# Fused attention and expert layer: the gate/up product in plain fp32, the short down parts in pairs, deeper rings

## Chip, cores, metric

The kernel runs on one core of one Trainium2 chip. The metric is device microseconds of one execution, as a median of several; smaller is better.

## What is computed

For 1024 tokens of width 256, the layer normalizes x, runs a retention-style attention with 8 heads in chunks, and adds a mixture of experts: 64 experts of width 176, six chosen for each token, beside a shared expert. Cut to the expert part that matters here:

```python
scores = softmax(x @ gate_w.T)
topk_w, topk_ids = top_k(scores, 6)            # normalized into comb[token, expert]
gu = einsum('th,efh->tef', x, w_gate_up)       # 64 experts, 2*176 columns
g, u = gu[..., :176], gu[..., 176:]
act = silu(g) * u * comb[:, :, None]
routed = einsum('tef,ehf->th', act, w_down)
out = x + attention(xn) + routed + shared(xn)
```

## The kernel before, in words

**Stages.** The first 50 us normalize x, route the tokens, compute q, k and v, and build for each expert a list of at most 128 tokens. Then come 65 tiles, one for each expert and one extra for the expert whose list was too long. After them come the shared expert and the attention by chunks of 128 tokens, while GpSimd sums the six expert rows of each token.

**A tile** is one expert on up to 128 tokens. GpSimd gathers the tokens' rows from a table in HBM by an indirect DMA (`gather`, L465). TensorE transposes the rows (`trans_x`, L1158, two transposes of 128 columns), ScalarE copies the result out of PSUM as the rounded high part xT (L580) and VectorE subtracts to get the low part (`x_low`, L839). ScalarE rounds the 704 gate/up columns of the expert's weights (`split_w`, L574) and VectorE takes the low part of them (`w_low`, L834). TensorE then does six reduced-precision (float32r) matmuls of 352 columns (`gate_up`, L1172): three passes over the two halves of the 256 inputs. ScalarE applies silu (L586), VectorE multiplies by the up half and the token's weight (L826), TensorE transposes the 176 activations (`trans_act`, L1182, two transposes), ScalarE copies them out (L592). The down product (`down`) is one fp32 matmul over 128 rows (L1200) and one over the 48 rows that remain (L1201), both of 256 columns, into one PSUM bank. ScalarE copies y out (L599), and GpSimd scatters it to `picks` in HBM by an indirect DMA (`scatter`, L471).

**Order.** Each engine's order is written out by hand. TensorE's, for tile t, is `gate_up(t+1)`, `trans_x(t+2)`, `trans_act(t)`, `down(t-1)` (`expert_pe`). GpSimd alternates one gather and one scatter, after eight gathers ahead of the loop. Rows have 8 buffers (AHEAD) and y has 4. Weights have a ring of 16 slots; SyncE loads a slot's next expert when the down product of its tile is done (`y_ps`, L355) and when the load two before it has landed (L358). An fp32 matmul stands in the profile as two MATMUL and two LDWEIGHTS instructions.

Of the kernel before, what the change touches and what calls it, by code (L numbers as in the profile page):

```python
# [29 lines left out]
TILE_BITS = 7  # L30
F1 = P
# [16 lines left out]
LATE = 4  # L48
AHEAD = 8
# [14 lines left out]
def build(nc, x, wq, wkv, bq, bkv, gate, sgu, sdn, w1, w2, c32, c16, out):  # L64
# [8 lines left out]
    with ExitStack() as ctx:  # L73
# [62 lines left out]
        digits = slab("digits", AHEAD * ROW)  # L136
# [54 lines left out]
        w2_sb = view(w2_slab, 0, RING, H)[0:F2]  # L191
# [4 lines left out]
        scol = sb("scol", [P, 8], i32)  # L196
        rows = view(digits, 0, AHEAD, ROW)
        rows_h = digits.bitcast(f16).rearrange("p (a r) -> p a r", r=2 * ROW)
        xT_both = sb("xT_both", [P, 4, H])
        xT, xT_lo = xT_both[:, 0:2, :], xT_both[:, 2:4, :]  # L200
        wkv_hi = xT_both.rearrange("p (k a) h -> p k (a h)", k=NG)
        sg = sb("sg", [P, 2, F])
        act = sb("act", [P, 2, 2 * P])
        aT = sb("aT", [P, 2, 2 * P])
        with nc.sbuf_tensor("xn_lo1", [P, T], f32) as xn_lo1:
            xn_lo = (xn_lo0, xn_lo1)
        y = sb("y", [P, 4, H])
        kv = sb("kv", [P, NC, 2 * H])
# [9 lines left out]
        with nc.sbuf_tensor("picked_rows", [P, 2 * (TOPK + 1) * H], f32) as picks_slab:  # L218
            back_a = view(picks_slab, 0, 2, TOPK + 1, H)
        back = [back_a[:, 0], back_a[:, 1], back_b[:, 0], back_b[:, 1]]  # L220
        w_split = slab("w_split", 6 * 4 * F)
        w_hi = view(w_split, 0, 4, 4 * F)
        w_lo = view(w_split, 4 * 4 * F, 2, 4 * F)
# [42 lines left out]
        xT_ps, xT_sb, xlo_sb = sem("xT_ps"), sem("xT_sb"), sem("xlo_sb")  # L266
        whi_sb, wlo_sb = sem("whi_sb"), sem("wlo_sb")
# [3 lines left out]
        picks_out = [sem(f"picks_out{k}") for k in range(4)]  # L271
# [54 lines left out]
        def _(sp):  # L326
# [25 lines left out]
            with sp.Fori(0, E // RING - 1) as i:  # L352
                for s in range(RING):
# [8 lines left out]
                    sp.dma_start(w2_sb[:, s, :], w2[bass.ds(e, 1), :, :].rearrange("a p c -> p (a c)"))\  # L362
                        .then_inc(w_in[s], 16)

            for j in range(EXTRA):
                sp.wait_ge(y_ps, E - RING + j + 1)
                sp.wait_ge(ov_expert_ready, j + 1)
                e = sp.value_load(ov_e[0:1, j:j + 1], min_val=0, max_val=E - 1)
                sp.dma_start(w1_sb[:, j, :], w1[bass.ds(e, 1), :, :].rearrange("a p c -> p (a c)"))\
                    .then_inc(w_in[j], 16)  # L370
                sp.dma_start(w2_sb[:, j, :], w2[bass.ds(e, 1), :, :].rearrange("a p c -> p (a c)"))\
                    .then_inc(w_in[j], 16)
# [12 lines left out]
            with sp.If(n_ov > 0):  # L385
                with sp.Fori(0, n_ov) as j:
# [7 lines left out]
                    sp.dma_start(w2_sb[:, 0, :], w2[bass.ds(e, 1), :, :].rearrange("a p c -> p (a c)"))\  # L394
# [25 lines left out]
        def _(pool):  # L420
# [39 lines left out]
            nc.gpsimd.memset(rows[:], 0.0).then_inc(rows_zero, 1)  # L460
            pool.wait_ge(rows_zero, 1)
            pool.wait_ge(table_out, 32)

            def gather(r):
                pool.indirect_dma_start(  # L465
                    out=rows[:, r, :], out_offset=None, in_=table,
# [3 lines left out]
            def scatter(k):  # L470
                pool.indirect_dma_start(  # L471
                    out=picks, out_offset=bass.IndirectOffsetOnAxis(ap=scol[:, k % 8:k % 8 + 1], axis=0),
                    in_=y[:, k % 4, :], in_offset=None,
                    bounds_check=T * TOPK - 1, oob_is_err=False).then_inc(picks_out[k % 4], 16)
# [29 lines left out]
            with pool.If(n_ov > 0):  # L504
                with pool.Fori(0, n_ov) as j:
# [3 lines left out]
                        out=rows[:, 0, :], out_offset=None, in_=table,  # L509
# [29 lines left out]
        def _(act_e):  # L539
# [28 lines left out]
            def split_w(i, k):  # L568

                t = i * RING + k  # L570
                act_e.wait_ge(w_in[k % RING], i * 32 + 32 * (k // RING + 1))
                if not (isinstance(t, int) and t < 4):
                    act_e.wait_ge(gu_ps, t - 3)
                nc.scalar.copy(rr(w_hi[:, k % 4, :]), w1_sb[:, k % RING, 0:4 * F]).then_inc(whi_sb, 1)  # L574

            def evac_xT(t, k):
                act_e.wait_ge(xT_ps, t + 1)
                if not (isinstance(t, int) and t < 2):
                    act_e.wait_ge(gu_ps, t - 1)
                nc.scalar.copy(rr(xT[:, k % 2, :]), ps[k % 2][:, 0:H]).then_inc(xT_sb, 1)  # L580

# [6 lines left out]
            def evac_aT(t, k):  # L588
                act_e.wait_ge(aT_ps, t + 1)
                if not (isinstance(t, int) and t < 2):  # L590
                    act_e.wait_ge(y_ps, t - 1)
                nc.scalar.copy(aT[:, k % 2, :], ps[4 + k % 2][:, 0:2 * P]).then_inc(aT_sb, 1)  # L592

            def evac_y(t, k, first):
                act_e.wait_ge(y_ps, t + 1)
                if not first:

                    act_e.wait_ge(picks_out[k % 4], (t - k) * 4 + 16 * (k // 4))
                nc.scalar.copy(y[:, k % 4, :], ps[6 + k % 2][:, 0:H]).then_inc(y_sb, 1)  # L599
# [9 lines left out]
            for c in range(NC):  # L609
# [13 lines left out]
                if c == NC - 3:  # L623
                    act_e.wait_ge(diag_ps, 1)
                if c >= NC - 3 and c < NC - 1:
                    split_w(0, c - (NC - 3))
            evac_xT(0, 0)
            split_w(0, 2)
            silu(0, 0)
            evac_xT(1, 1)  # L630


            def expert_act(i, k, ahead=3):
                t = i * RING + k
                if not (isinstance(t, int) and t < 2):
# [9 lines left out]
            for k in range(6):  # L645
                expert_act(0, k)
            with act_e.Fori(0, E // RING - 1) as i:
                for k in range(6, RING + 6):
                    expert_act(i, k)
            for k in range(6, RING + EXTRA):  # L650
                expert_act(E // RING - 1, k, ahead=min(3, RING + EXTRA - 1 - k))
            for k in range(RING + EXTRA - 2, RING + EXTRA):
# [5 lines left out]
            with act_e.If(n_ov > 0):  # L658
                with act_e.Fori(0, n_ov) as j:
                    act_e.wait_ge(ov_w_in, j * 32 + 32)  # L660
                    nc.scalar.copy(rr(w_hi[:, 0, :]), w1_sb[:, 0, 0:4 * F]).then_inc(whi_sb, 1)
                    act_e.wait_ge(xT_ps, j + (TILES + 1))
                    nc.scalar.copy(rr(xT[:, 0, :]), ps[0][:, 0:H]).then_inc(xT_sb, 1)
# [37 lines left out]
        def _(dve):  # L701
# [127 lines left out]
            def w_low(t, k):  # L829

                dve.wait_ge(whi_sb, t + 1)
                if not (isinstance(t, int) and t < 2):
                    dve.wait_ge(gu_ps, t - 1)
                V.tensor_tensor(rr(w_lo[:, k % 2, :]), w1_sb[:, k % RING, 0:4 * F], w_hi[:, k % 4, :],  # L834
                                ALU.subtract).then_inc(wlo_sb, 1)

            def x_low(t, k):
                dve.wait_ge(xT_sb, t + 1)
                V.tensor_tensor(rr(xT_lo[:, k % 2, :]), ps[k % 2][:, 0:H], xT[:, k % 2, :], ALU.subtract)\  # L839
                    .then_inc(xlo_sb, 1)  # L840


# [42 lines left out]
            def extra_weight(r, n, chained):  # L885

                chained(V.tensor_tensor(ov_comb[:], rows[:, r, H:H + E], ov_one[:, n, :], ALU.mult))
                chained(V.tensor_reduce(ov_s[:, 4:5], ov_comb[:], AX, ALU.add))

            def extra_place_of(r, n, chained):  # L890

                chained(V.tensor_tensor(ov_comb[:], rows_h[:, r, J0:J0 + E], ov_one[:, n, :], ALU.mult))
# [9 lines left out]
            w_low(0, 0)  # L902
            x_low(0, 0)
            dve.wait_ge(act_zero, 1)
            w_low(1, 1)
            gate_up(0, 0, rows[:, 0, H:H + 1])
            x_low(1, 1)


            def expert_dve(t, k, first=False, last=False):  # L910
                ahead = not (last and k >= RING + EXTRA - 2)
                if ahead:
                    w_low(t + 2, k + 2)
# [6 lines left out]
                else:  # L920
                    gate_up(t + 1, k + 1, rows[:, (k + 1) % AHEAD, bass.ds(t + (H + 1), 1)])
                if ahead:
                    x_low(t + 2, k)


                if not first:
                    dve.wait_ge(picks_out[k % 4], (t - k) * 4 + 16 * (k // 4 - 1))
# [3 lines left out]
                else:  # L931
                    place = rows_h[:, k % AHEAD, bass.ds(t + J0, 1)]
                V.tensor_tensor(scol[:, k % 8:k % 8 + 1], place, zbase[:, bass.ds(t, 1)], ALU.add)\
                    .then_inc(scol_ready, 1)
                nxt = fetched_at(k) if last else k
                if nxt is not None:

                    r = nxt % AHEAD
# [475 lines left out]
```

## Time and profile before

| | us |
|---|---|
| median of 3 runs | 279.45 (278.96 to 279.79) |
| the profiled execution, its own time | 278.96 |
| its span, first to last instruction | 277.1 |
| TensorE busy | 265.8 |
| GpSimd busy | 187.7 |
| VectorE busy | 167.6 |
| ScalarE busy | 161.2 |

The time of an execution is 1.86 us more than its span. Busy times overlap, so they don't add up to the span. The engines are PE (TensorE's matmuls), PEld (its weight loads), DVE (VectorE), ACT (ScalarE), POOL (GpSimd) and SPq (SyncE's queue of DMAs).

### The profile page before, as it was taken

The page shows a single profiled execution, that of the slowest core. Times are in us where ns is not written, and L with a number is a line of the kernel's source. Part 1 is how long each engine was busy: PE and PEld are TensorE (multiplying, and loading weights), DVE is VectorE, ACT ScalarE, POOL GpSimd, SP SyncE. Part 2 cuts the span into 40 slices and gives each one's busy share as a digit, 9 for nine tenths or more (in the row PEclk, how much of TensorE's full clock was granted, in tenths as well). Part 3 has the DMA queues.
Part 4 walks back from the last instruction along what each step waited for, and adds up shares of the span by engine and source line. Part 5 has one row for each costly group of instructions (what it writes and reads, how often), then busy time and mean ns, then how long its engine had stood idle before and what let it go on. Part 6 is the DMA issues. An engine that isn't in the chain of part 4 may idle for free.

```text
span 277.1 us, 6626 instructions
## 1 busy us (share of the span) xinstructions
PE 265.8 (96%) x1778; PEld 191.3 (69%) x1778; DVE 167.6 (60%) x485; ACT 161.2 (58%) x412; POOL 187.7 (68%) x175
## 2 busy tenths in 40 slices
PE   8899989699999999999999999999999999979995
PEld 6676656477777777777777777777777754468873
DVE  3959965489766575665656666566575535154452
ACT  1357963676777767767677776776767532411111
POOL 1194856557877777777777777777775450999940
PEclk9999999999999999999999999999999999999999
DMA  6998822879889988898889988899661115976111
GB/s 225 299 382 287 293 58 66 274 264 311 276 285 294 293 294 267 301 284 293 248 262 293 295 279 289 274 301 300 186 197 59 42 46 197 395 269 225 41 38 59
DMA packets 28391, 64.70 MB, mean 233 GB/s; under 512 B 6180, under 2 KB 14092, under 8 KB 28368
## 3 DMA queue, kind: packets, MB, share of 16 engines
q1 hardware_dynamic: 20704, 48.02, 52.7%
q0 software_dynamic: 7664, 16.41, 18.0%
q8 instruction: 11, 0.18, 0.3%
q14 instruction: 12, 0.10, 0.1%
HBM read 58.67 MB, written 11.01 MB: 251 GB/s over the span
## 4 chain that ended last, share of the span: by engine, by line
PE 86%; DVE 8%; DMA 2%; ACT 1%; issue 1%; SPq 0%; DVEq 0%
PE ps_four L1172 28%; PE ps L1201 14%; PE ps L1200 10%; PE ps_four L1158 5%; PE ps L1182 5%; PE ps_four L1263 5%; PE ps L1301 4%; PE ps_four L1080 2%; PE ps_four L1113 2%; PE ps_four L1283 2%; DVE one_hots L781 2%; DMA x_slab<-in_x 1%; PE ps L1310 1%; PE ps L1071 1%; PE ps_four L1125 1%; DVE one_hots L770 1%
## 5 line engine op out<-in xcount | busy, mean ns | idle before, releaser
L465 POOL DMA_INDIRECT digits<-table,gcol x65 | 69.2, 1065 | 27.6 <-ACT y L599 12.0
L471 POOL DMA_INDIRECT picks<-y,scol x65 | 66.7, 1027 | 25.4 <-issue 18.0
L1172 PE MATMUL ps_four<-w_split,xT_both 128*128 128x352 f32 x390 | 80.6, 341 | 1.5 <-ACT xT_both L580 1.4
L1172 PEld LDWEIGHTS ps_four<-w_split,xT_both 128*128 128x128 f32 x390 | 61.2, 188 | 23.3 <-issue 22.7
L826 DVE SCALAR_TENSOR_TENSOR act<-ps_four,digits,sg 128x176 f32<-128x176 f32 x64 | 25.6, 400 | 55.9 <-ACT sg L586 51.3
L834 DVE TENSOR_TENSOR w_split<-w_ring,w_split 128x704 fp32r<-128x704 f32 x65 | 57.3, 882 | 0.6 <-issue 0.4
L574 ACT CAST w_split<-w_ring 128x704 fp32r<-128x704 f32 x65 | 51.0, 785 | 0.0
L599 ACT COPY y<-ps 128x256 f32<-128x256 f32 x65 | 24.3, 374 | 42.5 <-PE ps L1201 38.9
L1201 PE MATMUL ps<-w_slab,aT 48*128 48x256 f32 x130 | 45.2, 428 | 0.0
L1200 PE MATMUL ps<-w_ring,aT 128*128 128x256 f32 x130 | 39.0, 382 | 0.0
L1201 PEld LDWEIGHTS ps<-w_slab,aT 48*128 48x128 f32 x130 | 19.1, 184 | 21.5 <-issue 21.5
L839 DVE TENSOR_TENSOR xT_both<-ps_four,xT_both 128x256 fp32r<-128x256 f32 x65 | 26.9, 414 | 2.5 <-ACT xT_both L580 2.5
L586 ACT ACTIVATE sg<-ps_four 128x176 f32<-128x176 f32 x65 | 20.6, 317 | 9.6 <-PE ps_four L1172 4.1
L1158 PE MATMUL ps_four<-k,digits 128*128 128x128 f32 x130 | 24.8, 272 | 0.7 <-ACT kv L611 0.7
L1182 PE MATMUL ps<-k,act 128*128 128x128 f32 x130 | 24.8, 273 | 0.1
L592 ACT COPY aT<-ps 128x256 f32<-128x256 f32 x65 | 24.6, 378 | 0.1
L580 ACT CAST xT_both<-ps_four 128x256 fp32r<-128x256 f32 x65 | 24.2, 372 | 0.6 <-PE ps_four L1158 0.5
L1200 PEld LDWEIGHTS ps<-w_ring,aT 128*128 128x128 f32 x130 | 19.6, 191 | 0.3 <-issue 0.3
L1158 PEld LDWEIGHTS ps_four<-k,digits 128*128 128x128 f32 x130 | 18.0, 139 | 2.5 <-ACT kv L611 1.1
L697 ACT COPY w_slab<-ps 128x256 f32<-128x256 f32 x8 | 3.0, 372 | 27.1 <-PE ps L1316 18.2
L1182 PEld LDWEIGHTS ps<-k,act 128*128 128x128 f32 x130 | 16.2, 141 | 0.5 <-DVE act L826 0.5
L1263 PE MATMUL ps_four<-xnT,sgu_sb 128*128 128x512 f32 (+1 forms) x32 | 13.9, 592 | 0.0
(176 smaller groups left out, 332.0 us busy)
## 6 DMA issues: line engine op xcount, KB each, us to landing
w_ring<-in_w SPq DMA_DIRECT2D x65, 480.0 KB, 3.6
w_slab<-in_w SPq DMA_DIRECT2D x65, 48.0 KB, 4.5
picked_rows<-picks SPq DMA_DIRECT2D x4, 768.0 KB, 4.6
back_b<-picks SPq DMA_DIRECT2D x4, 768.0 KB, 5.7
digits<-table,gcol POOLq DMA_INDIRECT x65, 4.5
picks<-y,scol POOLq DMA_INDIRECT x65
x_slab<-in_x SPq DMA_DIRECT2D x4, 256.0 KB, 3.5
table<-tab_slab POOLq DMA_DIRECT2D x1, 1024.0 KB, 8.3
```

The source lines that it names most:

```text
L465: pool.indirect_dma_start(out=rows[:, r, :], out_offset=None, in_=table, in_offset=bass.IndirectOffsetOnAxis(ap=gcol[:, r:r + 1], axis=0), ...
L471: pool.indirect_dma_start(out=picks, out_offset=bass.IndirectOffsetOnAxis(ap=scol[:, k % 8:k % 8 + 1], axis=0), in_=y[:, k % 4, :], in_off ...
L574: nc.scalar.copy(rr(w_hi[:, k % 4, :]), w1_sb[:, k % RING, 0:4 * F]).then_inc(whi_sb, 1)
L826: V.scalar_tensor_tensor(act[:, k % 2, 0:F], ps[2 + k % 2][:, F:2 * F], comb, sg[:, k % 2, :], ALU.mult, ALU.mult).then_inc(act_sb, 1)
L834: V.tensor_tensor(rr(w_lo[:, k % 2, :]), w1_sb[:, k % RING, 0:4 * F], w_hi[:, k % 4, :], ALU.subtract).then_inc(wlo_sb, 1)
L839: V.tensor_tensor(rr(xT_lo[:, k % 2, :]), ps[k % 2][:, 0:H], xT[:, k % 2, :], ALU.subtract)\
L1158: ins = nc.tensor.transpose(ps[k % 2][:, h * P:(h + 1) * P], rows[:, r, h * P:(h + 1) * P], ident)
L1172: ins = mm(ps[2 + k % 2][:, 0:2 * F], rr(a[:, k % 2, h * P:(h + 1) * P]), rr(b[:, k % (2 if b is w_lo else 4), h * 2 * F:(h + 1) * 2 * F]) ...
L1182: ins = nc.tensor.transpose(ps[4 + k % 2][:, h * P:(h + 1) * P], act[:, k % 2, h * P:(h + 1) * P], ident)
L1200: mm(ps[6 + k % 2][:, 0:H], aT[:, k % 2, 0:P], w1_sb[:, slot, 4 * F:W1C], start=True, stop=False)
L1201: mm(ps[6 + k % 2][:, 0:H], aT[0:F2, k % 2, P:2 * P], w2_sb[0:F2, slot, :], start=False, stop=True).then_inc(y_ps, 1)
L1263: ins = mm(ps[(m % 2) * 2 + o][0:fw, :], sgu_sb[:, k, o * FS + f * P:o * FS + f * P + fw], xnT[:, k, n * 512:(n + 1) * 512], start=(k == 0 ...
```

## The change

Four things. The gate/up product becomes two fp32 matmuls (one for each half of the 256 inputs) that read the weights where the DMA put them, so the splitting of weights and of xT falls away. xT is copied out of PSUM by VectorE, once. The 48-row down parts of two tiles are issued next to each other after every second tile; the activations and weights of odd tiles lie on partitions 64 to 111 instead of 0 to 47 for it. Rows and y get sixteen buffers each (eight rows in a new slab that GpSimd clears, eleven of the y in the old token table), and the first sixteen gathers are issued ahead of the loop.

```diff
-LATE = 4
-AHEAD = 8
+REST_AT = (0, 64)
+REST_COLS = (P, 64)
+Y_RING = 16
+LATE = 6
+AHEAD = 16
...
-        LISTED = (8,)
-        STORES = [len(range(k, TILES, 4)) for k in range(4)]
+        LISTED = (4,)
+        STORES = [len(range(k, TILES, Y_RING)) for k in range(Y_RING)]
...
-            for k in range(1, 4):
+            for k in range(1, Y_RING):
                 engine.wait_ge(picks_out[k], 16 * STORES[k])
...
+            def w2_rows(slot):
+                return slice(REST_AT[slot % 2], REST_AT[slot % 2] + F2)
...
-                sp.dma_start(w2_sb[:, slot, :], w2[e, :, :]).then_inc(w_in[slot], 16)
+                sp.dma_start(w2_sb[w2_rows(slot), slot, :], w2[e, :, :]).then_inc(w_in[slot], 16)
...
-            nc.gpsimd.memset(rows[:], 0.0).then_inc(rows_zero, 1)
-            pool.wait_ge(rows_zero, 1)
+            nc.gpsimd.memset(rows_of[0], 0.0).then_inc(rows_zero, 1)
+            pool.wait_ge(diag_ps, 1)
+            nc.gpsimd.memset(rows_of[1], 0.0).then_inc(rows_zero, 1)
+            pool.wait_ge(rows_zero, 2)
...
-            fetch(0, 0)
             with pool.Fori(0, E // RING - 1) as i:
-                for k in range(1, RING + 1):
+                for k in range(RING):
                     fetch(i * RING + k, k)
-                    store(i * RING + (k - 1), k - 1)
-            for k in range(1, RING + EXTRA + 1):
-                if fetched_at(k) is not None:
-                    fetch(E - RING + fetched_at(k), fetched_at(k))
-                store(E - RING + k - 1, k - 1)
+                    store(i * RING + k, k)
+            pool.wait_ge(gcol_ready, E - AHEAD + 2)
+            gather(0)
+            for k in range(RING + EXTRA):
+                store(E - RING + k, k)
...
-            def split_w(i, k):
...
-            def evac_xT(t, k):
...
-                if not (isinstance(t, int) and t < 2):
-                    evac_y(t - 2, k - 2, isinstance(t, int) and t < 6)
-                if ahead >= 3:
-                    split_w(i, k + 3)
+                if k % 2 == 1 and not (isinstance(t, int) and t < 3):
+                    for back_by in (3, 2):
+                        evac_y(t - back_by, k - back_by, isinstance(t, int) and t - back_by < Y_RING)
                 if ahead >= 1:
                     silu(t + 1, k + 1)
-                if ahead >= 2:
-                    evac_xT(t + 2, k)
                 evac_aT(t, k)
...
-            def w_low(t, k):
...
-            def x_low(t, k):
...
+            def evac_xT(t, k):
+                dve.wait_ge(xT_ps, t + 1)
                 if not (isinstance(t, int) and t < 2):
                     dve.wait_ge(gu_ps, t - 1)
+                V.tensor_copy(xT[:, k % 2, :], ps[k % 2][:, 0:H]).then_inc(xT_sb, 1)
...
-                pe.wait_ge(whi_sb, t + 1)
                 pe.wait_ge(xT_sb, t + 1)
-                for n, (a, b, ready) in enumerate(((xT, w_hi, None), (xT_lo, w_hi, xlo_sb), (xT, w_lo, wlo_sb))):
...
+                for h in range(NG):
+                    ins = mm(ps[2 + k % 2][:, 0:2 * F], xT[:, k % 2, h * P:(h + 1) * P],
+                             w1_sb[:, slot, h * 2 * F:(h + 1) * 2 * F], start=(h == 0), stop=(h == NG - 1))
                 ins.then_inc(gu_ps, 1)
...
-                for h in range(2):
+                for h, at in enumerate((0, REST_COLS[k % 2])):
                     ins = nc.tensor.transpose(ps[4 + k % 2][:, h * P:(h + 1) * P],
-                                              act[:, k % 2, h * P:(h + 1) * P], ident)
+                                              act[:, k % 2, at:at + P], ident)
...
+            def down_rest(k, slot):
+                rest = slice(REST_AT[k % 2], REST_AT[k % 2] + F2)
+                return mm(ps[6 + k % 2][:, 0:H], aT[rest, k % 4, P:2 * P], w2_sb[rest, slot, :], start=False, stop=True)
...
-                mm(ps[6 + k % 2][:, 0:H], aT[0:F2, k % 2, P:2 * P], w2_sb[0:F2, slot, :],
-                   start=False, stop=True).then_inc(y_ps, 1)
...
                 if not first:
                     down(t - 1, k - 1, (k - 1) % RING, listed)
+                if k % 2 == 0 and not first:
+                    for kk in (k - 2, k - 1):
+                        down_rest(kk, kk % RING).then_inc(y_ps, 1)
```

## Rows read from the trace of the kernel before

**Rows 1.** The page: busy times, and two of its lines of 40 slices.
```profile
PE 265.8 (96%) x1778; PEld 191.3 (69%) x1778; DVE 167.6 (60%) x485; ACT 161.2 (58%) x412; POOL 187.7 (68%) x175
...
PE   8899989699999999999999999999999999979995
...
DMA  6998822879889988898889988899661115976111
```

**Rows 2.** The chain that ended last, in order of time: start us, us, what.
```profile
57.97 1.18 PE ps_four L1172 x6
...
220.81 1.17 PE ps_four L1172 x6
```

**Rows 3.** Timeline of one tile: start us, us, engine, line, operation, tiles, count.
```profile
151.01 1.23 PE L1172 MATMUL ps_four<-w_split,xT_both 128*128 128x352 f32 x6
...
152.08 0.38 PE L1158 MATMUL ps_four<-k,digits 128*128 128x128 f32 x2
...
152.30 0.38 PE L1182 MATMUL ps<-k,act 128*128 128x128 f32 x2
...
152.50 0.37 ACT L580 CAST xT_both<-ps_four 128x256 fp32r<-128x256 f32 x1
152.51 0.60 PE L1200 MATMUL ps<-w_ring,aT 128*128 128x256 f32 x2
...
153.04 0.70 PE L1201 MATMUL ps<-w_slab,aT 48*128 48x256 f32 x2
...
153.67 1.24 PE L1172 MATMUL ps_four<-w_split,xT_both 128*128 128x352 f32 x6
```

**Rows 4.** Groups of weight loads by line and shape: busy us, mean ns | idle before.
```profile
L1201 PEld LDWEIGHTS ps<-w_slab,aT 48*128 48x128 f32 x130 | 19.1, 184 | 21.5 <-issue 21.5
...
L1301 PEld LDWEIGHTS ps<-sact,sdn_sb 96*128 96x128 f32 x32 | 4.8, 191 | 0.0
```

**Rows 5.** The chain again, and a matmul group: the stages behind the tiles.
```profile
228.51 13.75 PE ps_four L1263 x32
...
249.43 0.66 PE ps_four L1283 x16
...
L1283 PE MATMUL ps_four<-x_slab,kT 32*128 32x128 f32 x128 | 5.8, 295 | 1.8 <-DVE route L1027 1.6 <-DVE sact L1012 0.2
```

**Rows 6.** VectorE reading PSUM (groups by line), and its release of TensorE (chain).
```profile
L839 DVE TENSOR_TENSOR xT_both<-ps_four,xT_both 128x256 fp32r<-128x256 f32 x65 | 26.9, 414 | 2.5 <-ACT xT_both L580 2.5
...
222.87 0.41 DVE act L826
...
223.33 0.44 PE ps L1182 x2
```

**Rows 7.** Timeline of GpSimd, from its clearing of the rows to the last sum.
```profile
37.02 2.44 POOL L460 MEMSET digits<- 128x2816 f32 x1 [0.95 <-DVE one_hots L781]
42.95 1.10 POOL L465 DMA_INDIRECT digits<-table,gcol  x1 [3.49 <-DVE gcol L806]
...
64.01 1.48 POOL L465 DMA_INDIRECT digits<-table,gcol  x1 [0.30 <-ACT y L599]
...
77.03 1.24 POOL L465 DMA_INDIRECT digits<-table,gcol  x1 [0.30 <-issue]
...
206.87 1.02 POOL L471 DMA_INDIRECT picks<-y,scol  x1 [0.30 <-issue]
...
227.40 0.98 POOL L471 DMA_INDIRECT picks<-y,scol  x1 [0.30 <-issue]
...
265.80 0.72 POOL L530 TENSOR_TENSOR tab_slab<-back_b 128x256 f32<-128x256 f32 x1
```

**Rows 8.** Timeline of SyncE's queue: the last load of the weight ring.
```profile
185.20 0.33 SPq L360 DMA_DIRECT2D w_ring<-in_w  x1
```

**Rows 9.** The chain behind the tiles, and its last sum but one.
```profile
226.54 1.97 PE ps L1253 x16
...
272.22 0.44 DVE res L1040
```

More of the change, by code:

```diff
@@ L195, in build @@
         gcol = sb("gcol", [P, AHEAD], i32)
[L196 to L201, printed above, removed]
+        scol = sb("scol", [P, Y_RING], i32)
+        with nc.sbuf_tensor("wkv_hi", [P, NG, 2 * H], f32) as wkv_hi_t:
+            wkv_hi = wkv_hi_t[:]
+        xT = sb("xT", [P, 2, H])
+        y_more = sb("y_more", [P, 2, H])
         sg = sb("sg", [P, 2, F])
         act = sb("act", [P, 2, 2 * P])
-        aT = sb("aT", [P, 2, 2 * P])
+        aT = sb("aT", [P, 4, 2 * P])
         with nc.sbuf_tensor("xn_lo1", [P, T], f32) as xn_lo1:
@@ L207, in build @@
         y = sb("y", [P, 4, H])
+        y_slots = [y[:, n, :] for n in range(4)] + [tab_slab[:, n * H:(n + 1) * H] for n in range(Y_RING - 5)]
+        y_slots.append(y_more[:, 0, :])
         kv = sb("kv", [P, NC, 2 * H])
@@ L270, in build @@
         y_ps, y_sb = sem("y_ps"), sem("y_sb")
-        picks_out = [sem(f"picks_out{k}") for k in range(4)]
+        picks_out = [sem(f"picks_out{k}") for k in range(Y_RING)]
         act_zero, silu_zero = sem("act_zero"), sem("silu_zero")
@@ L465, in gather @@
                 pool.indirect_dma_start(
-                    out=rows[:, r, :], out_offset=None, in_=table,
+                    out=row(r), out_offset=None, in_=table,
                     in_offset=bass.IndirectOffsetOnAxis(ap=gcol[:, r:r + 1], axis=0),
@@ L508, in _ @@
                     pool.indirect_dma_start(
-                        out=rows[:, 0, :], out_offset=None, in_=table,
+                        out=row(0), out_offset=None, in_=table,
                         in_offset=bass.IndirectOffsetOnAxis(ap=ov_idx[:, 0:1], axis=0),
@@ L589, in evac_aT @@
                 act_e.wait_ge(aT_ps, t + 1)
-                if not (isinstance(t, int) and t < 2):
-                    act_e.wait_ge(y_ps, t - 1)
-                nc.scalar.copy(aT[:, k % 2, :], ps[4 + k % 2][:, 0:2 * P]).then_inc(aT_sb, 1)
+                if not (isinstance(t, int) and t < 4):
+                    act_e.wait_ge(y_ps, t - 3)
+                nc.scalar.copy(aT[:, k % 4, :], ps[4 + k % 2][:, 0:2 * P]).then_inc(aT_sb, 1)
             def evac_y(t, k, first):
@@ L901, in _ @@
             pieces = (extra_expert, extra_base, extra_select, extra_place, extra_hot, extra_hot_rest)
-            w_low(0, 0)
-            x_low(0, 0)
             dve.wait_ge(act_zero, 1)
-            w_low(1, 1)
-            gate_up(0, 0, rows[:, 0, H:H + 1])
-            x_low(1, 1)
+            evac_xT(0, 0)
+            evac_xT(1, 1)
+            gate_up(0, 0, row(0)[:, H:H + 1])
             def expert_dve(t, k, first=False, last=False):
-                ahead = not (last and k >= RING + EXTRA - 2)
-                if ahead:
-                    w_low(t + 2, k + 2)
+                if not (last and k >= RING + EXTRA - 2):
+                    evac_xT(t + 2, k)
                 if last and k >= RING - 1:
@@ L920, in expert_dve @@
                 else:
-                    gate_up(t + 1, k + 1, rows[:, (k + 1) % AHEAD, bass.ds(t + (H + 1), 1)])
-                if ahead:
-                    x_low(t + 2, k)
+                    gate_up(t + 1, k + 1, row((k + 1) % AHEAD)[:, bass.ds(t + (H + 1), 1)])
                 if not first:
-                    dve.wait_ge(picks_out[k % 4], (t - k) * 4 + 16 * (k // 4 - 1))
+                    dve.wait_ge(picks_out[k % Y_RING], (t - k) + 16 * (k // Y_RING))
                 if last and k >= RING:
@@ L947, in _ @@
                     pieces_at[k](0, link)
-            with dve.Fori(0, E // RING - 1) as i:
-                for k in range(8, RING + 8):
+            with dve.Fori(0, E // RING - 2) as i:
+                for k in range(Y_RING, RING + Y_RING):
                     expert_dve(i * RING + k, k)
-            for k in range(8, RING + EXTRA):
+            for k in range(RING + EXTRA):
                 if k - 1 in LISTED:
@@ L1164, in gate_up @@
                     pe.wait_ge(act_sb, t - 1)
-                pe.wait_ge(whi_sb, t + 1)
                 pe.wait_ge(xT_sb, t + 1)
-                for n, (a, b, ready) in enumerate(((xT, w_hi, None), (xT_lo, w_hi, xlo_sb), (xT, w_lo, wlo_sb))):
-                    if ready is not None:
-                        pe.wait_ge(ready, t + 1)
-                    for h in range(NG):
-                        ins = mm(ps[2 + k % 2][:, 0:2 * F], rr(a[:, k % 2, h * P:(h + 1) * P]),
-                                 rr(b[:, k % (2 if b is w_lo else 4), h * 2 * F:(h + 1) * 2 * F]),
-                                 start=(n == 0 and h == 0), stop=(n == 2 and h == NG - 1))
+                for h in range(NG):
+                    ins = mm(ps[2 + k % 2][:, 0:2 * F], xT[:, k % 2, h * P:(h + 1) * P],
+                             w1_sb[:, slot, h * 2 * F:(h + 1) * 2 * F], start=(h == 0), stop=(h == NG - 1))
                 ins.then_inc(gu_ps, 1)
@@ L1246, in _ @@
                     down(t, 0, 0)
+                    down_rest(0, 0).then_inc(y_ps, 1)
             pe.wait_ge(y_sb, n_ov + TILES)
```

108 lines of the change are left out of this document (42 added, 66 removed).

## The prediction

> **What bounds the kernel now.** I read the page first: TensorE is busy 96% of the span and its slices stand at 9 through nearly all of the tiles, while the DMA engines stand at 8 or 9 [rows 1]. So two candidates remain, and the chain of waits decides: between 57.97 and 220.81 us it runs through TensorE alone, tile after tile, 61 of them in 162.84 us, 2.67 us each [rows 2]. The timeline gives the parts of a tile, from start to start [rows 3]: the six gate/up matmuls 1.07, the two transposes of x 0.22, the two of the activations 0.21, the 128-row down part 0.53, the 48-row one 0.63; sum 2.66. GpSimd's timeline is read next, because it looks idle for a third of the page and is not: a gather or a scatter follows the last without a free moment, 97 steps from 77.03 to 206.87 us, 1.34 us each [rows 7]. Two make a tile, 2.68 us. GpSimd runs at TensorE's pace by accident, and any gain on TensorE must be held against it.
>
> **What a switch costs.** The two down parts do the same number of columns, yet take 0.53 and 0.63. The plain price of an fp32 matmul is read where many stand in a row: sixteen of 512 columns take 13.75 us, 0.86 each, or 0.43 for 256 columns [rows 5]. So 0.10 is lost after the 128-row part and 0.20 in the 48-row one. The weight loads say why: those of the 48-row part wait 21.5 us in 65 tiles, 0.33 each, for nothing that the profile names, while loads of 96 rows in a later stage wait 0.0 [rows 4]. The array is emptied when the matmuls go from 128 rows to the short form (0.10), the first load of weights is then uncovered (0.10 in it), and emptied again on the way back (0.10).
>
> **The change on TensorE, for two tiles.** Gate/up becomes two fp32 matmuls of 352 columns: 0.86 x 352/512 = 0.59 each, 1.18 for a tile, against 1.07; by itself that is dearer. Behind the short parts its first load is uncovered, 0.10 more. The short parts now come once in two tiles. I take it that the two run side by side, as they stand on different halves of the array's rows (0 to 63 and 64 to 127) and write different banks. The row that is nearest is the attention's score product: eight fp32 matmuls of 32 rows on four row groups, 16 MATMULs (128 over 8 chunks), 128 columns each, take 0.66 us with load and emptying [rows 5], where 8 x 0.86 x 128/512 = 1.72 would be needed one after the other. So a pair of short parts takes what one took, 0.63. The bounds: 0.63, and 0.63 + 0.43 = 1.06 one after the other.
>
> One wait is new. VectorE copies xT, starting as ScalarE does now, 0.42 after the transposes of x begin [rows 3], for 0.41 (the subtraction of the same shape [rows 6]); TensorE follows 0.05 after VectorE's end (222.87 + 0.41 to 223.33 [rows 6]). So weights are ready to load 0.88 after the transposes begin. In a tile without short parts TensorE has by then done 0.22 + 0.21 + 0.43 = 0.86 and would already have the load behind it; load and wait cost 0.02 + 0.10 = 0.12. In a tile with short parts the 0.73 that they add hide it. Bounds for this wait: 0, and 0.40 if the copy queues behind one multiply of the activations (0.41 [rows 6]). I take 0.12, since in program order the copy goes first.
>
> Tile with short parts: 0.12 + 1.18 + 0.43 + 0.53 + 0.63 = 2.89. Tile without: 0.10 + 1.18 + 0.43 + 0.43 = 2.14. Two tiles: 5.03 against 5.32 (2 x 2.66), 0.29 less. Over 61 tiles, 30.5 pairs: 8.8 us. The first three tiles and the last one gain and lose some tenths each way (a longer gate/up, one copy less in the chain); taken at zero. The profiled execution takes 278.96, so the sum is 270.2; the median of the runs lies 0.5 above the profiled one, hence 270.7.
>
> **What costs nothing, and its cover.** ScalarE and VectorE lose the splitting; neither ended a tile. ScalarE's two y copies in a row begin when the short parts end, and the down part that needs the bank comes a gate/up and four transposes later, 1.7 us against about 0.8. The second clearing of 2.44 us fits between 39.46 and the first gather at 42.95, which waits for the token lists [rows 7]; without that cover the first rows would be late by at most 2.4. Eight more gathers ahead put the first scatter off by some 10 us; sixteen y buffers take that. For GpSimd's total: 129 steps of 1.34 from 42.95, and the slow stretch from 64.01 to 77.03 (8 steps of 1.63, 2.3 us more [rows 7]), put the last scatter at 218.1 at the earliest, and TensorE's last y comes near 218. GpSimd thus is no longer tied to each tile but would end level with it. Behind it lie 5.7 us of slack: its sums end at 266.5, the result that needs them comes at 272.22 [rows 7, 9]. Weight loads: the last ring load is issued at 185.20 for a tile that starts near 218 [rows 2, 8], so even some 20 us more would not be seen. Waiting for sixteen scatter semaphores instead of four adds 12 waits to GpSimd and SyncE, estimated at a microsecond, within that slack. The token list moves four tiles earlier with the same work. Everything from 226.54 on stays as it is [rows 9].
>
> **Rivals.**
> *One after the other.* If the short parts don't overlap, two tiles take 5.03 + 0.43 = 5.46, 0.14 more than now: 30.5 x 0.14 = 4.3, 283.7 for the median. It decides from the point where the pair takes over 0.63 + 0.29 = 0.92 us. For it: nothing in the trace overlaps 48-row matmuls. Against it: the score product. This is also the case in which the change doesn't do what it says.
>
> *Staggered.* An fp32 matmul is two MATMULs. If they must go strictly in program order, the first part's two and the second's two overlap only in the middle: 0.63 + 0.21 = 0.84, two tiles 5.24, 0.08 less than now, 2.4 in all, 277.0. Against it: in that order the eight score matmuls would need nine steps of 0.11, about 1.2 with load and emptying, and took 0.66 [rows 5]. The Trainium skill, "TensorE: Matmul & The Clock Gate", Part 3, section "The mechanism", says that matmuls are "pc-monotone in start AND end", never reordered; held to the letter, that is this case, and the score rows speak against it for fp32.
>
> *GpSimd becomes the end.* If the slow steps of 1.63 held for a third of the 129, the last scatter would come at 42.95 + 86 x 1.34 + 43 x 1.63 = 228.3, 0.9 later than now. The sums behind it would then end the kernel, 5.7 - 0.9 = 4.8 before today's end: 274.7. For it: no free moment now [rows 7]. Against it: 1.02 and 0.30 of issue hold for 130 us with the DMA engines at 8 and 9 [rows 1, 7].
>
> **Chances.** Side by side 0.76, with 267 (no wait for xT: 30.5 x 0.41 = 12.5) to 279 (a wait of 0.40: nearly the whole gain) for the bounds and 267 to 275 for the likely part; staggered 0.08; one after the other 0.10; GpSimd 0.06. The range reaches from 266.5 to 279.0 and leaves out the serial case and little more. A measurement can tell 0.3%, 0.8 us, from no change: faster 0.80, same 0.07, slower 0.13 (the serial case, and waits that I haven't seen).
>
> **What would show it.** In the profile after: gate/up as four MATMULs of 352 columns, 0.30 apart; the two short parts starting within 0.02 us of each other, the pair in 0.63; tiles of 2.1 and 2.9 us by turns; a TensorE wait for VectorE's xT copy near 0.1 in every second tile; GpSimd still without a free moment until it ends close to TensorE. Wrong if the short parts start 0.4 apart, if the wait for xT passes 0.4, or if TensorE waits for gathered rows.

## The result, and the profile after

The changed kernel takes 277.41 us (median of 12 runs, 272.93 to 280.97) against 280.35 for the kernel before on the same chip (12 runs, 278.84 to 283.97); the ratio is 0.980, with a 95% interval of 0.976 to 0.985, so it is faster by 4.2 to 6.8 us. That ratio is of the runs within 1.5% of their kernel's fastest, five of the twelve here and eleven of the twelve before; the other seven, at granted clocks of 0.973 to 0.981 over the execution, are in the median alone, which is therefore only 1.0% lower. The profiled run took 274.55, 4.4 less than that of before; its span is 5.3 shorter, and 2.75 us lie outside the span where 1.86 did.

The page of the changed kernel says the same as before of the bound: TensorE is busy 95% of the span.

```profile
span 271.8 us, 5880 instructions
PE 259.1 (95%) x1648; PEld 167.2 (62%) x1648; DVE 114.7 (42%) x412; ACT 102.0 (38%) x282; POOL 186.2 (68%) x176
```

The chain that ended last, in order of time (start us, us, what): L1139 is gate/up, L1129 the transposes of x, L1148 those of the activations, L1171 the 128-row down part, L1162 the short parts, L1227 the first matmuls behind the tiles.

```profile
58.77 1.38 PE ps_four L1139 x4
...
122.67 1.38 PE ps_four L1139 x4
124.05 0.22 PE ps_four L1129 x2
124.27 0.22 PE ps L1148 x2
124.48 0.43 PE ps L1171 x2
124.92 1.32 PE ps_four L1139 x4
126.23 0.22 PE ps_four L1129 x2
126.45 0.22 PE ps L1148 x2
126.67 0.43 PE ps L1171 x2
127.10 0.63 PE ps L1162 x4
...
214.78 1.40 PE ps_four L1139 x4
...
219.07 0.36 ACT tab_slab L597
...
219.47 0.70 PE ps L1171 x2
...
221.26 1.97 PE ps L1227 x16
```

Read it against [rows 2, 3]. Two tiles run from 122.67 to 127.74 (127.10 + 0.63), 5.07 us, where they took 5.32. The four MATMULs of the two short parts take 0.63 together, what one part alone took before. TensorE's timeline shows them starting two at a time (here in the pair ahead of these tiles):

```profile
121.96 0.49 PE L1162 MATMUL ps<-w_slab,aT 48*128 48x256 f32 x2
122.28 0.38 PE L1162 MATMUL ps<-w_slab,aT 48*128 48x256 f32 x2
```

From the fourth tile's gate/up to that of the 65th, 61 tiles take 214.78 - 58.77 = 156.01; before it was 162.84 [rows 2]. This stretch is the best measure here: in every profiled run of this study the granted clock was 1.00 between 60 and 180 us. Behind it 0.75 is given back: from the last tile's gate/up to the first matmul behind the tiles it is 6.48, before 226.54 - 220.81 = 5.73 [rows 2, 9]. About half of that is seen above: the last 128-row part, at 219.47, waits for ScalarE's copy of y to clear its bank.

The timeline of the same tiles (start us, us, engine, line, operation, tiles, count, and in brackets the idle time before and what ended it):

```profile
124.30 0.42 DVE L817 COPY xT<-ps_four 128x256 f32<-128x256 f32 x1 [2.02 <-PE ps_four L1129]
124.78 0.89 PEld L1139 LDWEIGHTS ps_four<-w_ring,xT 128*128 128x128 f32 x4 [0.27 <-DVE xT L817]
127.03 0.30 PEld L1162 LDWEIGHTS ps<-w_slab,aT 48*128 48x128 f32 x4 [0.33 <-issue]
127.66 0.30 PEld L1139 LDWEIGHTS ps_four<-w_ring,xT 128*128 128x128 f32 x2 [0.33 <-issue]
```

The new wait is in the second row: in a tile without short parts the load of gate/up's weights is released by VectorE's copy of xT. The last two rows are the two sides of a pair of short parts: 0.33 without a weight load, as in [rows 4], but on the way in and out of 33 blocks in place of 65.

GpSimd's timeline, in the same columns (L478 gathers rows, L484 scatters y, L538 sums):

```profile
43.74 1.10 POOL L478 DMA_INDIRECT digits<-table,gcol  x1 [1.11 <-DVE gcol L790]
...
66.02 1.03 POOL L484 DMA_INDIRECT picks<-y,scol  x1 [0.30 <-issue]
...
194.63 1.02 POOL L478 DMA_INDIRECT digits<-table,gcol  x1 [2.73 <-DVE gcol L910]
...
222.88 0.99 POOL L484 DMA_INDIRECT picks<-y,scol  x1 [0.30 <-issue]
```

Between 43.74 and 190.88 it never pauses; in the end it waits for TensorE's y. The slow steps of 1.63 that [rows 7] has after 64 us are gone: behind the first, a step takes 1.30 to 1.34.

### The profile page after: what moved, and what is told of

Its sections match the earlier page's. It is cut to its first block, busy times and chain, and to the rows that moved or that the text cites. A ratio compares the mean times of both kernels' runs of the same rounds, so it can differ in the third digit from the quotient of the medians.

```text
span 271.8 us, 5880 instructions
## 1 busy us (share of the span) xinstructions
PE 259.1 (95%) x1648; PEld 167.2 (62%) x1648; DVE 114.7 (42%) x412; ACT 102.0 (38%) x282; POOL 186.2 (68%) x176
## 4 chain that ended last, share of the span: by engine, by line
PE 86%; DVE 9%; DMA 2%; issue 1%; ACT 1%; SPq 0%; DVEq 0%
PE ps_four L1139 33%; PE ps L1171 10%; PE ps L1162 8%; PE ps_four L1129 5%; PE ps L1148 5%; PE ps_four L1237 5%; PE ps L1275 4%; PE ps_four L1051 3%; PE ps_four L1084 2%; PE ps_four L1257 2%; DMA x_slab<-in_x 2%; DVE one_hots L765 2%; PE ps L1284 1%; PE ps L1042 1%; PE ps_four L1096 1%; DVE one_hots L754 1%
## 5 line engine op out<-in xcount | busy, mean ns | idle before, releaser
L1139 PE MATMUL ps_four<-w_ring,xT 128*128 128x352 f32 x260 | 93.9, 484 | 1.7 <-DVE xT L817 1.7
L817 DVE COPY xT<-ps_four 128x256 f32<-128x256 f32 x65 | 27.6, 425 | 104.5 <-PE ps_four L1129 102.0
L1139 PEld LDWEIGHTS ps_four<-w_ring,xT 128*128 128x128 f32 x260 | 44.0, 189 | 35.4 <-issue 16.0
L484 POOL DMA_INDIRECT picks<-tab_slab,scol x44 | 44.5, 1012 | 18.3 <-issue 10.1
L478 POOL DMA_INDIRECT digits<-table,gcol x33 | 33.7, 1022 | 13.3 <-issue 7.9
L1171 PE MATMUL ps<-w_ring,aT 128*128 128x256 f32 x130 | 39.0, 382 | 0.5 <-ACT tab_slab L597 0.5
L478 POOL DMA_INDIRECT more_rows<-table,gcol x32 | 32.6, 1018 | 9.8 <-issue 7.9
L1148 PE MATMUL ps<-k,act 128*128 128x128 f32 x130 | 24.9, 273 | 0.7 <-DVE act L810 0.7
L1162 PE MATMUL ps<-w_slab,aT 48*128 48x256 f32 x130 | 23.2, 428 | 0.0
L484 POOL DMA_INDIRECT picks<-y,scol x17 | 17.3, 1015 | 6.6 <-issue 4.0
L597 ACT COPY tab_slab<-ps 128x256 f32<-128x256 f32 x44 | 14.4, 375 | 16.5 <-PE ps L1162 16.5
L1171 PEld LDWEIGHTS ps<-w_ring,aT 128*128 128x128 f32 x130 | 19.6, 191 | 0.9 <-ACT tab_slab L597 0.9
L1148 PEld LDWEIGHTS ps<-k,act 128*128 128x128 f32 x130 | 16.2, 141 | 1.4 <-DVE act L810 1.1
L1162 PEld LDWEIGHTS ps<-w_slab,aT 48*128 48x128 f32 x130 | 9.9, 184 | 10.9 <-issue 10.9
L1129 PEld LDWEIGHTS ps_four<-k,digits 128*128 128x128 f32 x66 | 9.2, 141 | 9.4 <-issue 5.0
L1129 PEld LDWEIGHTS ps_four<-k,more_rows 128*128 128x128 f32 x64 | 9.0, 141 | 8.3 <-issue 5.0
L1129 PE MATMUL ps_four<-k,digits 128*128 128x128 f32 x66 | 12.7, 273 | 0.7 <-ACT kv L609 0.7
L810 DVE SCALAR_TENSOR_TENSOR act<-ps_four,more_rows,sg 128x176 f32<-128x176 f32 x32 | 12.6, 393 | 0.0
```

The lines of the kernel that those rows point to most:

```text
L478: pool.indirect_dma_start(out=row(r), out_offset=None, in_=table, in_offset=bass.IndirectOffsetOnAxis(ap=gcol[:, r:r + 1], axis=0), bounds ...
L484: pool.indirect_dma_start(out=picks, out_offset=bass.IndirectOffsetOnAxis(ap=scol[:, k % Y_RING:k % Y_RING + 1], axis=0), in_=y_slots[k % ...
L597: nc.scalar.copy(y_slots[k % Y_RING], ps[6 + k % 2][:, 0:H]).then_inc(y_sb, 1)
L817: V.tensor_copy(xT[:, k % 2, :], ps[k % 2][:, 0:H]).then_inc(xT_sb, 1)
L1129: ins = nc.tensor.transpose(ps[k % 2][:, h * P:(h + 1) * P], row(r)[:, h * P:(h + 1) * P], ident)
L1139: ins = mm(ps[2 + k % 2][:, 0:2 * F], xT[:, k % 2, h * P:(h + 1) * P], w1_sb[:, slot, h * 2 * F:(h + 1) * 2 * F], start=(h == 0), stop=(h ...
```

## The experiments

Where a kernel is held against the changed one, the length of the 61 tiles (from the fourth gate/up to the 65th, in the chain; in e4, whose chain leaves TensorE there, by TensorE's timeline) is given beside the ratio to the kernel before. In three kernels in which TensorE waits, the granted clock falls late in this stretch, and the length holds that: to 0.87 in e3 (200 to 210 us), 0.53 in e9 (206 to 213) and 0.50, the lower level of 1.2 GHz, in e4 (224.9 to 229).

| kernel | ratio to before, 95% interval | 61 tiles, us |
|---|---|---|
| before | 1 | 162.84 |
| changed | 0.980 (0.976 to 0.985) | 156.01 |
| changed, once more (e5) | 0.983 (0.978 to 0.988) | 156.02 |
| short parts on the same rows (e1) | 1.031 (1.026 to 1.036) | 169.19 |
| transposes first (e2; e6) | e6: 0.960 (0.956 to 0.964) | 149.62; 149.63 |
| old rings, 8 rows and 4 y (e3) | 0.999 (0.993 to 1.005) | 163.25 |
| 8 rows, 16 y (e7) | 0.994 (0.990 to 0.998) | 159.05 |
| 16 rows, 4 y (e9) | 1.023 (1.017 to 1.029) | 168.04 |
| splitting kept, 8 rows, 16 y (e4) | 1.026 (1.017 to 1.034) | 167.76 |
| xT by ScalarE (e8) | 0.977 (0.972 to 0.981) | 154.13 |
| a needless pass of VectorE (e10) | 0.987 (0.980 to 0.995) | 156.13 |
| a needless pass of ScalarE (e11) | 0.977 (0.967 to 0.986) | 156.01 |

**Are the short parts side by side?** e1 puts both on rows 0 to 47, and leaves all else as it is:

```
-REST_AT = (0, 64)
-REST_COLS = (P, 64)
+REST_AT = (0, 0)
+REST_COLS = (P, P)
```

> The changed kernel with both short parts on partitions 0 to 47, next to each other as before. If they ran side by side because they stood on different halves of the array, they now go one after the other: the pair takes 0.63 + 0.43 = 1.06 us, and 32 pairs add 13.8 us to the span of 271.8: 285.6. If only the neighbourhood mattered (the array emptied once for two tiles instead of twice), the pair stays at 0.63 and the span at 271.8. If the two had been staggered in the changed kernel, the step is about half, 278.

The chain of e1 at the same place:

```profile
128.63 0.43 PE ps L1171 x2
129.06 1.06 PE ps L1162 x4
130.12 0.49 PE ps_four L1139
```

The pair takes 1.06 instead of 0.63, the 0.43 of one plain 256-column part. 61 tiles are 13.2 longer, and 30.5 x 0.43 = 13.1. That the parts stand on different rows is worth this much; without it the change would be slower than the kernel before. (The span, expected at 285.6, is 288.5; 1.9 of the difference lies ahead of the fourth tile, at 60.69 for 58.77.)

**What is left on TensorE?** e2 issues the two transposes of x (for the tile after next) ahead of gate/up, where the change has them behind:

```
+                if ahead >= 2:
+                    k2 = k + 2
...
                 if ahead >= 1:
                     k1 = k + 1
                     gate_up(t + 1, k1, k1 % RING, w_in[k1 % RING], i * 32 + 32 * (k1 // RING + 1))
-                if ahead >= 2:
-                    k2 = k + 2
```

> The changed kernel with the transposes of x for tile t+2 issued before the gate/up of tile t+1 instead of behind it, so that VectorE's copy has a whole gate/up to hide behind. If the wait for xT costs 0.12 to 0.19 us in every second tile, two tiles fall from 5.07 to 5.13 us to 4.94, and the span by 4 to 6 us to about 267. If the wait was not on the path, or if GpSimd sets the end, the span stays at 271.8.

The four runs of e2 lie between 266.05 and 271.37, too wide apart for a ratio, though its 61 tiles are 6.4 us shorter (0.4 of it because this stretch now holds one pair of transposes less). e6 is the same kernel, with e5, the changed kernel, beside it on one chip:

> The changed kernel itself once more, so that the next three can be held against it on the same chip. Two tiles take 5.07 us by the chain of waits, the pair of short parts 0.63 in it; ratio to the kernel before 0.975 to 0.985. Both theories expect the same.

> The transposes of x ahead of gate/up, held against the changed kernel of the same call. If the wait for VectorE's copy of xT (0.13 in every second tile) and the uncovered first load of gate/up (0.20 behind a pair of short parts) are what is left on TensorE, two tiles take 4.90 instead of 5.07, 30.5 pairs 5.3 us less, and the time stands 5 to 6.5 us below the changed kernel. Rival: GpSimd, which has 129 steps of 1.33 us from about 45 us on, ends at 217 at the earliest and becomes the end; then at most 3 us are gained.

The chain of e6:

```profile
118.26 0.63 PE ps L1162 x4
118.89 0.37 PE ps_four L1129 x2
119.26 1.19 PE ps_four L1139 x4
...
121.10 0.22 PE ps_four L1129 x2
121.32 1.19 PE ps_four L1139 x4
```

Gate/up now takes 1.19 wherever it stands, its plain price (four MATMULs of 0.30); in the changed kernel it took 1.38 behind a pair and 1.32 behind the wait. The uncovered load has moved to the transposes (0.37 where 0.22 is their price). Two tiles take 4.90, as expected (124.16 for the next gate/up behind a pair, less 119.26), and the median is 268.82 against 275.97 for e5, 7.2 less where 5 to 6.5 were expected: the better version, 4.0% below the kernel before. The rival, GpSimd as the end, is not the case yet but near: its last gather is issued at 192.07, and it paused only from 211.20 on, for 1.6 us, before the last three scatters.

**What do the rings do?** Three kernels take the rings back: e3 both, e7 the rows (eight in place of sixteen), e9 the y (four). With fewer rows (e3, e7) come the order of GpSimd's work and the waits of before; e9 keeps the order of the changed kernel. From e3, and then from e9:

```
-AHEAD = 16
+AHEAD = 8
...
-Y_RING = 16
+Y_RING = 4
```

```
-                nc.scalar.copy(y_slots[k % Y_RING], ps[6 + k % 2][:, 0:H]).then_inc(y_sb, 1)
...
+                nc.scalar.copy(y_slots[k % 4], ps[6 + k % 2][:, 0:H]).then_inc(y_sb, 1)
```

> The changed kernel with the old depths: eight buffers of rows, four of y, gathers and scatters by turns as before. If GpSimd binds each tile once the buffers are few, a tile takes two of its steps, 2 x 1.33 = 2.66 us, as before the change, and the span returns to about 277. If the deeper rings did nothing, it stays at 271.8.

> The changed kernel with eight buffers of gathered rows as before, and still sixteen of y. Theory: what counts is that GpSimd can issue sixteen gathers before the first y is there. With eight it stands still until the first y at about 64 us and has done 10 steps by then instead of 16; 6 steps of 1.34 are 8 us that it never makes up, as it runs without a pause afterwards: TensorE goes at 5.07 for two tiles at first, then waits for gathered rows, and the time is 279 to 284, no gain over the kernel before. Rival: the y buffers are what the old rings lacked (the stalls there named scatters), eight buffers of rows are enough, and the time is that of the changed kernel, within 1.5 us.

> The changed kernel with sixteen buffers of rows, and four of y as before. Theory: both rings are needed, for two different ends of the same stretch. GpSimd makes its sixteen gathers early, so it doesn't stand still; but it alternates gathers and scatters until its last gather at about 194 us, with 48 scatters made, and with four y buffers TensorE can then be at the 52nd tile at most, where the changed kernel is at the 56th. The remaining tiles go at 2.54, so the tiles end 8 to 10 us later than in the changed kernel, at 229 to 231, and the time is 279 to 284, no gain over the kernel before. In the tiles ScalarE's y copies wait for scatters. Rival: the early gathers are all that counts, GpSimd then never pauses, and the time is within 2 us of the changed kernel.

In e3 tiles go at the new pace until 124 us (the chain has 1.38 and 1.32 for gate/up, as in the changed kernel), and at 126.37 its first wait for a scatter begins. The groups of waits between 60 and 210 us (what waited for what: us in total, times, longest):

```profile
ACT y L598 <- DMA picks<-y,scol: 33.7, 22, 3.3
```

Nothing is gained. In e7 the cause is seen in the first tiles (the fourth gate/up starts at 61.00), in GpSimd's timeline:

```profile
55.24 1.00 POOL L478 DMA_INDIRECT digits<-table,gcol  x1 [0.31 <-issue]
59.85 0.99 POOL L478 DMA_INDIRECT digits<-table,gcol  x1 [3.62 <-DVE gcol L910]
62.10 0.99 POOL L478 DMA_INDIRECT digits<-table,gcol  x1 [1.25 <-DVE gcol L910]
65.21 1.03 POOL L484 DMA_INDIRECT picks<-y,scol  x1 [2.12 <-ACT y L598]
```

With eight rows GpSimd is idle for 7.0 us here, where 0.9 is usual for three steps, and every later step comes that much later. TensorE keeps 5.07 until 193; then its chain runs through two gathers, the first of which lands 6.76 us after its issue, and the gain shrinks to 0.6%:

```profile
199.65 6.76 DMA digits<-table,gcol
...
215.88 2.40 DMA digits<-table,gcol
```

In e9 GpSimd starts early but TensorE may be only four tiles ahead of the scatters, and ScalarE's y copies wait for them between 60 and 210 us:

```profile
ACT y L597 <- DMA picks<-y,scol: 59.1, 33, 6.2
```

The first matmul behind the tiles comes at 234.84 (229 to 231 expected), and the median, 287.55, is above that of the kernel before and above the expected 279 to 284. GpSimd's last gather alone waits 7.71 us for its index, which VectorE makes late; the expectation had left that out, and the lower clock behind that wait. So each ring alone gives little or a loss, and both together the whole gain.

**What does plain fp32 buy?** e4 keeps the splitting and its fp32r matmuls, with paired short parts and sixteen y; its weights leave room for eight rows only.

```
-                    ins = mm(ps[2 + k % 2][:, 0:2 * F], xT[:, k % 2, h * P:(h + 1) * P],
-                             w1_sb[:, slot, h * 2 * F:(h + 1) * 2 * F], start=(h == 0), stop=(h == NG - 1))
+                for n, (a, b, ready) in enumerate(((xT, w_hi, None), (xT_lo, w_hi, xlo_sb), (xT, w_lo, wlo_sb))):
...
+                        ins = mm(ps[2 + k % 2][:, 0:2 * F], rr(a[:, k % 2, h * P:(h + 1) * P]),
+                                 rr(b[:, k % (2 if b is w_lo else 4), h * 2 * F:(h + 1) * 2 * F]),
+                                 start=(n == 0 and h == 0), stop=(n == 2 and h == NG - 1))
```

> The changed kernel with the gate/up product as it was (weights and xT split by ScalarE and VectorE, six reduced-precision matmuls), with the paired short parts, sixteen y buffers and eight row buffers. By TensorE's rows alone two tiles take 4.7 us instead of 5.1, 61 tiles 12 us less, a span of about 259. If GpSimd's 129 steps of 1.33 to 1.34 us decide, its last scatter comes at 216 to 218 and the span is 261 to 266. If ScalarE, with 2.2 us of work in a tile, falls behind, the span stays above 268.

While nothing makes TensorE wait, two tiles take 4.82 in e4's chain (78.18 to 83.00), less than the 5.07 of plain fp32:

```profile
78.18 1.16 PE ps_four L1188 x6
...
83.00 1.15 PE ps_four L1188 x6
...
222.46 2.46 DMA digits<-table,gcol
```

But the transposes of x wait for rows: 9.0 us between 60 and 210. In e7, which has the same rings, it is 1.0, and GpSimd's groups by line between 80 and 200 us say why (busy us, mean ns of one | idle before):

```profile
L480 POOL DMA_INDIRECT digits<-table,gcol x43 | 45.7, 1063 | 13.1 <-issue 10.7 <-ACT tab_slab L614 1.8 <-ACT y L614 0.6
L486 POOL DMA_INDIRECT picks<-tab_slab,scol x32 | 36.8, 1149 | 9.8 <-issue 8.2 <-ACT tab_slab L614 0.6 <-ACT y L614 0.3
```

A step of 1.06 to 1.15 where the changed kernel has 1.02. Two kernels ask which part of the splitting does that. Each adds one pass over a tile's gate/up weights to the changed kernel, into a spare buffer that nothing reads: e10 by VectorE,

```
+                    w = w1_sb[:, (k + 3) % RING, 0:4 * F]
...
+                    V.tensor_tensor(rr(spare), w, w, ALU.subtract).then_inc(spare_done, 1)
```

and e11 by ScalarE:

```
+                    nc.scalar.copy(rr(spare), w1_sb[:, (k + 3) % RING, 0:4 * F]).then_inc(spare_done, 1)
```

> The changed kernel with one needless pass of VectorE in each tile: it subtracts the gate/up weights of a tile from themselves (704 columns, as the splitting did) into a spare buffer. In the kernel with the splitting kept GpSimd's steps were slower (mean 1.06 to 1.15 us by line between 80 and 200 us, against 1.02 in the changed kernel). Theory: VectorE's passes over weights slow GpSimd's steps; then the mean is 1.05 or more here and some ten steps or more of 90 take over 1.1 us, and GpSimd, which ends level with TensorE, costs up to 3 us. Rival: it is ScalarE's cast, or something else in that kernel, and the mean stays 1.02 to 1.03, the time that of the changed kernel within 1 us.

> The same with ScalarE: one needless cast of the gate/up weights of a tile (704 columns) into a spare buffer. If ScalarE's casts are what slows GpSimd's steps, their mean is 1.05 us or more between 80 and 200 us; if it is VectorE's passes, it stays 1.02 to 1.03. The time: the cast takes 0.80 and ScalarE is idle for half of a tile, but it may make the activation or the copy of y late; at most 3 us more than the changed kernel.

The same group in e10, and then in e11:

```profile
L486 POOL DMA_INDIRECT picks<-tab_slab,scol x32 | 36.1, 1128 | 9.8 <-issue 6.4 <-ACT y_more L599 0.9 <-DVE gcol L915 0.9
```

```profile
L486 POOL DMA_INDIRECT picks<-tab_slab,scol x33 | 33.7, 1021 | 10.1 <-issue 7.6 <-ACT tab_slab L599 1.2 <-DVE gcol L915 0.6
```

It is VectorE's pass. e10's time is not told apart from the changed kernel's (61 tiles 156.13 against 156.01), though up to 3 us were expected; in e4 GpSimd sets the end. Its 87 steps between 80 and 200 us take 95.2 (the two rows above and two small groups of scatters, 9.3 and 3.4); at 1.02 they would take 88.7. These 6.5 us are most of the 8.7 that e4's tiles are longer than e7's: its last gather lands 6.6 later (222.46 + 2.46 against 215.88 + 2.40), 0.7 comes from an earlier start, and the rest from the lower clock behind that gather. Of the expected spans, 259 and 261 to 266 are missed, as they left out what eight rows cost (e7) and GpSimd's slower steps. The third, above 268, holds (287.5), but ScalarE, which was to cause it, is busy for only 104.4 of the 150 us from 60 to 210. The splitting with sixteen rows was not run.

**Is VectorE the right engine for xT?** e8 gives the copy to ScalarE, behind its activation:

```
+                nc.scalar.copy(xT[:, k % 2, :], ps[k % 2][:, 0:H]).then_inc(xT_sb, 1)
...
+                if ahead >= 2:
+                    evac_xT(t + 2, k)
...
-                if not (last and k >= RING + EXTRA - 2):
-                    evac_xT(t + 2, k)
```

> The changed kernel with xT copied by ScalarE, behind its activation, in place of VectorE. Theory: in a tile without short parts TensorE waits for this copy, so what makes it late is paid: the activation ends 0.10 after VectorE now starts, so two tiles take 5.18 instead of 5.07, 30.5 pairs 3.4 us more than the changed kernel, 2.5 to 4.5 with a slower copy. Rival: the copy has time to spare on either engine, and the time is that of the changed kernel within 0.8 us; then moving it to VectorE was worth nothing.

Both expectations missed. The timeline of e8:

```profile
124.71 0.32 ACT L584 ACTIVATE sg<-ps_four 128x176 f32<-128x176 f32 x1 [0.74 <-PE ps_four L1145]
124.93 0.37 ACT L625 COPY xT<-ps_four 128x256 f32<-128x256 f32 x1
125.35 0.30 PEld L1145 LDWEIGHTS ps_four<-w_ring,xT 128*128 128x128 f32 x2 [0.21 <-ACT xT L625]
```

The copy starts 0.22 after the activation and not 0.32, so it begins as early as VectorE's did, and takes 0.37 instead of 0.42. Two tiles take 5.01 to 5.02, and 61 tiles are 1.9 shorter than in the changed kernel. That part of the change costs a little.

## Why the prediction was right, and where its sizes were off

**The bound, and side by side** held: TensorE's chain sets the time before and after, and the pair takes 0.63. e1 gives the price of the rival, 1.06, exactly its upper bound. "Staggered" fell too: it needs 0.84, and the starts at 121.96 and 122.28 come in twos. The Trainium skill, "TensorE: Matmul & The Clock Gate", Part 3, "The mechanism", has matmuls start and end strictly in program order; for the two MATMULs of an fp32 matmul this case doesn't agree, at 0.63 and with these starts.

**Two tiles: 0.25 saved, not 0.29.** By the timeline's starts the tile with short parts takes what was forecast (124.78 to 127.67, 2.89), the other 2.19 (122.59 to 124.78) instead of 2.14. The price of 0.10 for the uncovered load behind the pair was about right by the starts (1.29 against 1.18); what the sum lacked is 0.03 to 0.05 between the 128-row part and the released load. The wait for xT was sized at 0.12; it costs 1.32 - 1.19 = 0.13. Over 30.5 pairs, 1.2 us of the 8.8 are gone.

**Not every pair is a regular one.** 30.5 x 5.07 = 154.6, and the 61 tiles took 156.01; before, 61 x 2.66 = 162.3 against 162.84. So irregular tiles cost 1.4 where they cost 0.6. Of this 0.8, 0.3 is the count: the 61 tiles are 30 pairs and one more tile with short parts, 2.82 and not half of 5.07. The rest is mostly pairs of 5.12 to 5.19 in place of 5.07: those ahead of 72 us, those with every sixteenth tile (89.36, 129.99, 170.62), and those from 189 us on. The second gate/up takes 1.37 to 1.42 there instead of 1.32. Its load starts 0.32 to 0.38 after the one before it ends, and 0.27 in the regular pair; why is not settled. In e6 every pair takes 4.89 or 4.90, but the one that holds eight small matmuls more (5.18), so it goes with the load behind the copy of xT.

**The ends were taken at zero,** and cost 0.75 behind the tiles: gate/up takes 0.23 more in the last one (1.40 for 1.17), and the rest is mostly the wait of its down part for a paired copy of y, which the prediction had ruled out for the regular tile only. Another 0.80 lies ahead of the fourth tile in this execution (58.77 against 57.97); e5 has 58.16 there, so most of it belongs to the execution: the first load of x takes 4.78 in this one and 4.03 before. In all: 8.8 - 1.2 - 0.8 - 0.75 = 6.05 forecast by the measured terms, against 4.2 to 6.8 measured.

The forecast itself, 270.7, was for the median. 277.41 lies in the range of 266.5 to 279.0, but above the likely part, which ends at 275. These terms make 2.75 of the 6.7 between; the kernel before took 0.9 more than in the sum (280.35 for 279.45), and the rest is what the median holds beyond the ratio, for which the prediction had no term. That the range still reached so far is luck: its upper end was set for a wait for xT of 0.40, which is not there.

**The rings were put among what costs nothing.** That is the step that said too little. The prediction saw that GpSimd's pace of 2.68 a tile ties TensorE, and that it "is no longer tied to each tile", but not that without the rings no part of the gain would stay (e3: 0.999). It had named, as a sign of being wrong, that TensorE waits for gathered rows; that came in e7, with the old depth of rows. It also carried the slow stretch of 1.63 over into GpSimd's sum; it went with the splitting, and e10 makes VectorE's passes its likely cause, which is not shown for the kernel before.

**That GpSimd would not become the end** held: its last waits for a copy of y are 2.86 and 1.97 us (to 216.06 and 220.30). In e6 one of 1.61 is left.

## What to carry to other kernels

When two engines run at the same pace, a gain on one is only had with enough buffers that the other may run ahead at the start and fall behind at the end; try the gain with the old buffers before you put it down to the faster code. A dearer instruction can pay by the memory and the passes that it saves; here plain fp32 costs 0.25 for two tiles (5.07 against 4.82) and leaves room for sixteen rows. Where a switch of the array's form leaves a load uncovered, put the cheapest load there.

## What the runs showed of the hardware

**VectorE's pass holds up a GpSimd step that starts in it.** The timeline of e10:

```profile
121.51 0.88 DVE L912 TENSOR_TENSOR end_of_picked_rows<-w_ring 128x704 fp32r<-128x704 f32 x1
121.64 1.66 POOL L480 DMA_INDIRECT digits<-table,gcol  x1 [0.30 <-issue]
...
124.39 0.89 DVE L912 TENSOR_TENSOR end_of_picked_rows<-w_ring 128x704 fp32r<-128x704 f32 x1
124.93 1.25 POOL L480 DMA_INDIRECT digits<-table,gcol  x1 [0.31 <-issue]
```

The first step starts 0.75 before the pass ends and takes 0.64 more than 1.02; the second starts 0.35 before its end and takes 0.23 more. In both, what is left of the pass, less 0.12, is added. The pass itself is not slowed: its mean is 0.885 between 80 and 200 us, and one that starts at 119.32, 0.33 after a step's start, takes 0.88. The Trainium skill, "SBUF — State Buffer", section "SBUF: two separate sides", says that VectorE and GpSimd share a pair of ports under an exclusive lock, which a VectorE operation with two inputs from SBUF takes too, against a GpSimd operation that reads SBUF; whichever starts second waits. The runs agree for a step that starts second: the subtraction holds it up, with means of 1.08 to 1.13 by group, and ScalarE's cast of the same weights doesn't, at 1.02 to 1.03. For a pass that starts second, as at 119.32, they don't agree.

**A load of weights that nothing covers costs about its own length.** Behind a pair of short parts gate/up was 0.19 dearer (1.38 against 1.19) and the transposes 0.15 (0.37 against 0.22). The groups of weight loads of the changed kernel between 80 and 180 us (busy us, mean ns of one | idle before) give the same lengths, 0.19 and 0.14:

```profile
L1139 PEld LDWEIGHTS ps_four<-w_ring,xT 128*128 128x128 f32 x156 | 26.4, 189 | 20.1 <-issue 7.6 <-DVE xT L817 4.3
L1129 PEld LDWEIGHTS ps_four<-k,more_rows 128*128 128x128 f32 x40 | 5.6, 140 | 5.2 <-issue 3.1
```
